# Gate and up products of the routed tiles: weight chunks stationary, tokens moving

### What is the reference?

```python
probs = jax.nn.softmax(x @ router_w.T, axis=-1)
topk_w, sel = jax.lax.top_k(probs, TOPK)                     # TOPK = 2 of 8 experts
combine = (jax.nn.one_hot(sel, E) * topk_w[..., None]).sum(axis=1)
h = jnp.einsum('td,eid->tei', x, w1)                          # 128 -> 512: gate 256, up 256
gate = jax.nn.silu(h[..., :INTER])                            # INTER = 256
y = h[..., INTER:] * gate
out = jnp.einsum('tei,ehi,te->th', y, w2, combine)            # 256 -> 128
```

### Which lines change?

Gate and up are computed transposed: for each of four chunks of 128 hidden units, the chunk of the weights is the stationary operand and the tile's 128 tokens (already transposed) move. The result has hidden units on the partitions, as the down product wants them, so the transposes of the gated values and VectorE's copies of them are gone, and the pipeline is one step shorter. The stationary operand stands at a fixed place: VectorE copies the 512 columns of the tile's expert to one of two buffers, one tile ahead, with the address from registers that VectorE now loads as well. Gate and up have PSUM banks of their own (two each), with a semaphore for each, and the gated values have three buffers.

```diff
-        self.xt_ps, self.hid_ps, self.ht_ps, self.y_ps = bank[0:2], bank[2:4], bank[6:8], bank[4:6]
+        self.xt_ps, self.gate_ps, self.up_ps, self.y_ps = bank[0:2], bank[2:4], bank[6:8], bank[4:6]
...
+        self.w_in = [flat[1][:, 1024 + 4 * P * k:1024 + 4 * P * (k + 1)] for k in range(2)]
...
         def hidden(i):
             pe.wait_ge(self.xt_copied, i + 1)
-            pe.wait_ge(self.wt_copied, 12)
+            pe.wait_ge(self.w_copied, i + 1)
             if i >= 2:
-                pe.wait_ge(self.h_done, i - 1)
-            nc.tensor.matmul(self.hid_ps[i % 2][:, :], self.x_t[i % 2], self.wt[:, bass.ds(offset[i], 4 * P)], start=True,
-                             stop=True).then_inc(self.hid_ready, 1)
-
-        def h_transpose(i):
-            pe.wait_ge(self.h_done, i + 1)
-            if i >= 2:
-                pe.wait_ge(self.ht_copied, i - 1)
-            for t in range(2):
-                mm = nc.tensor.transpose(self.ht_ps[i % 2][:, t * P:(t + 1) * P], self.h[i % 2][:, t * P:(t + 1) * P], pg.ident[:, :])
-            mm.then_inc(self.ht_ready, 1)
+                pe.wait_ge(self.ht_done, i - 1)
+            for t in range(4):
+                ps = (self.gate_ps, self.up_ps)[t // 2][i % 2]
+                mm = nc.tensor.matmul(ps[:, t % 2 * P:(t % 2 + 1) * P], self.w_in[i % 2][:, t * P:(t + 1) * P],
+                                      self.x_t[i % 2], start=True, stop=True)
+                if t % 2:
+                    mm.then_inc(self.up_ready if t == 3 else self.gate_ready, 1)
...
         x_transpose(0)
-        for i in range(self.TILES + 2):
+        for i in range(self.TILES + 1):
             if i + 1 < self.TILES:
                 x_transpose(i + 1)
             if i < self.TILES:
                 hidden(i)
-            if 1 <= i <= self.TILES:
-                h_transpose(i - 1)
-            if i >= 2:
-                output(i - 2)
+            if i:
+                output(i - 1)
...
-                act.wait_ge(self.hid_ready, i + 1)
+                act.wait_ge(self.gate_ready, i + 1)
...
+        offset = self.table_values(self.weight_table, mybir.EngineType.DVE, (NE - 1) * self.WEIGHT)
+        dve.wait_ge(self.wt_copied, 12)
+
+        def copy_w(i):
+            if i >= 2:
+                dve.wait_ge(self.up_ready, i - 1)
+            V.tensor_copy(self.w_in[i % 2], self.wt[:, bass.ds(offset[i], 4 * P)]).then_inc(self.w_copied, 1)
+
         def product(i):
             dve.wait_ge(self.silu_done, i + 1)
-            if i >= 2:
-                dve.wait_ge(self.ht_ready, i - 1)
-            V.tensor_tensor(self.h[i % 2], self.s[i % 2], self.hid_ps[i % 2][:, 2 * P:4 * P], ALU.mult).then_inc(self.h_done, 1)
-
-        def copy_h(i):
-            dve.wait_ge(self.ht_ready, i + 1)
-            if i >= 2:
-                dve.wait_ge(self.y_ready, i - 1)
-            V.tensor_copy(self.ht[i % 2], self.ht_ps[i % 2][:, 0:2 * P]).then_inc(self.ht_copied, 1)
-
-        for i in range(n + 1):
-            if i < n:
-                product(i)
-            if i >= 1:
-                copy_h(i - 1)
+            dve.wait_ge(self.up_ready, i + 1)
+            if i >= self.HID:
+                dve.wait_ge(self.y_ready, i - self.HID + 1)
+            V.tensor_tensor(self.ht[i % self.HID], self.s[i % self.HID], self.up_ps[i % 2][:, 0:2 * P], ALU.mult).then_inc(self.ht_done, 1)
+
+        copy_w(0)
+        for i in range(n):
+            if i + 1 < n:
+                copy_w(i + 1)
+            product(i)
```

More of the change, by code:

```diff
@@ L3003 @@
     TILES = 23
-    IN, OUT = 6, 4
+    IN, OUT, HID = 6, 4, 3
     WEIGHT = 6 * P
@@ L3016, in __init__ @@
             "preloaded shifted exp_done table_ready alibi_done"))
-        (self.xt_ready, self.xt_copied, self.hid_ready, self.silu_done, self.h_done, self.ht_ready, self.ht_copied, self.y_ready,
+        (self.xt_ready, self.xt_copied, self.w_copied, self.gate_ready, self.up_ready, self.silu_done, self.ht_done, self.y_ready,
          self.y_copied) = pg.sems("ex0", (
-            "xt_ready xt_copied hidden_ready silu_done h_done h_transposed ht_copied y_ready y_copied"))
+            "xt_ready xt_copied w_copied gate_ready up_ready silu_done ht_done y_ready y_copied"))
         self.scattered = pg.sems("sc0", "scattered0 scattered1 scattered2 scattered3")
@@ L3044, in late_buffers @@
         flat = [t[:, :, :].rearrange("p h d -> p (h d)") for t in o]
-        self.s, self.h, self.ht = ([flat[0][:, 512 * i + 256 * k:512 * i + 256 * (k + 1)] for k in range(2)] for i in range(3))
+        self.s, self.ht = ([flat[0][:, 768 * i + 256 * k:768 * i + 256 * (k + 1)] for k in range(self.HID)] for i in range(2))
         self.x_in = [flat[1][:, P * k:P * (k + 1)] for k in range(self.IN)]
         self.x_t = [flat[1][:, P * k:P * (k + 1)] for k in range(self.IN, self.IN + 2)]
+        self.w_in = [flat[1][:, 1024 + 4 * P * k:1024 + 4 * P * (k + 1)] for k in range(2)]
         self.y = [self.pg.moe_y_tile[:, k, :] for k in range(self.OUT)]
@@ L3268, in hidden @@
             pe.wait_ge(self.xt_copied, i + 1)
-            pe.wait_ge(self.wt_copied, 12)
+            pe.wait_ge(self.w_copied, i + 1)
             if i >= 2:
-                pe.wait_ge(self.h_done, i - 1)
-            nc.tensor.matmul(self.hid_ps[i % 2][:, :], self.x_t[i % 2], self.wt[:, bass.ds(offset[i], 4 * P)], start=True,
-                             stop=True).then_inc(self.hid_ready, 1)
-        def h_transpose(i):
-            pe.wait_ge(self.h_done, i + 1)
-            if i >= 2:
-                pe.wait_ge(self.ht_copied, i - 1)
-            for t in range(2):
-                mm = nc.tensor.transpose(self.ht_ps[i % 2][:, t * P:(t + 1) * P], self.h[i % 2][:, t * P:(t + 1) * P], pg.ident[:, :])
-            mm.then_inc(self.ht_ready, 1)
+                pe.wait_ge(self.ht_done, i - 1)
[5 more added lines that the diff above has]
+                    mm.then_inc(self.up_ready if t == 3 else self.gate_ready, 1)
         def output(i):
-            pe.wait_ge(self.ht_copied, i + 1)
+            if i == 0:
+                pe.wait_ge(self.wt_copied, 12)
+            pe.wait_ge(self.ht_done, i + 1)
             if i >= 2:
@@ L3287, in output @@
             for t in range(2):
-                mm = nc.tensor.matmul(self.y_ps[i % 2][:, 0:D], self.ht[i % 2][:, t * P:(t + 1) * P],
+                mm = nc.tensor.matmul(self.y_ps[i % 2][:, 0:D], self.ht[i % self.HID][:, t * P:(t + 1) * P],
                                       self.wt[:, bass.ds(offset[i] + (4 + t) * P, P)], start=(t == 0), stop=(t == 1))
@@ L3331, in copy_x @@
             if i >= 2:
-                act.wait_ge(self.hid_ready, i - 1)
+                act.wait_ge(self.up_ready, i - 1)
             nc.scalar.copy(self.x_t[i % 2], self.xt_ps[i % 2][:, 0:P]).then_inc(self.xt_copied, 1)
         copy_x(0)
-        for i in range(self.TILES + 2):
+        for i in range(self.TILES + 1):
             if i + 1 < self.TILES:
@@ L3339, in scalar @@
             if i < self.TILES:
-                act.wait_ge(self.hid_ready, i + 1)
-                if i >= 2:
-                    act.wait_ge(self.h_done, i - 1)
-                nc.scalar.activation(self.s[i % 2], self.hid_ps[i % 2][:, 0:2 * P], ACT.Silu).then_inc(self.silu_done, 1)
-            if i >= 2:
-                self.copy_y(act, nc.scalar.copy, i - 2)
+                act.wait_ge(self.gate_ready, i + 1)
+                if i >= self.HID:
+                    act.wait_ge(self.ht_done, i - self.HID + 1)
+                nc.scalar.activation(self.s[i % self.HID], self.gate_ps[i % 2][:, 0:2 * P], ACT.Silu).then_inc(self.silu_done, 1)
+            if i:
+                self.copy_y(act, nc.scalar.copy, i - 1)
     def copy_y(self, eng, copy, i):
```

### Where does the old version spend its time?

One profiled execution on the slowest core, in us unless ns is written; L12 is line 12 of the kernel. 1 busy time (PEld: TensorE's weight loads), 2 busy tenths in 40 slices (PEclk: granted clock), 3 DMA queues, 4 the chain that ended last, 5 costly groups with the idle time before them and its releaser, 6 DMA issues. The chain is left out here.

```text
span 652.3 us, 12859 instructions
## 1 busy us (share of the span) xinstructions
PE 586.7 (90%) x4660; PEld 471.1 (72%) x4676; DVE 431.3 (66%) x1122; ACT 314.0 (48%) x672; POOL 252.6 (39%) x349
## 2 busy tenths in 40 slices
PE   3978998999988589978999989999998999999998
PEld 2556477888887456665666668888887778888886
DVE  3485755657777734356777665665674877888886
ACT  3586234343433535444444435555544566666653
POOL 3311820465767860164102002443566313443330
PEclk9989989999999879987999999999997999999999
DMA  7601200775100022111000002000020012222001
GB/s 211 152 1 39 71 2 1 280 302 144 63 15 10 32 61 81 52 35 27 2 1 3 3 24 76 1 3 2 20 68 12 1 67 81 82 81 81 33 33 32
DMA packets 35693, 37.25 MB, mean 57 GB/s; under 512 B 8232, under 2 KB 28840, under 8 KB 35632
## 3 DMA queue, kind: packets, MB, share of 16 engines
q1 hardware_dynamic: 34608, 34.34, 17.1%
q0 software_dynamic: 1024, 2.10, 1.1%
HBM read 23.48 MB, written 12.55 MB: 55 GB/s over the span
## 5 line engine op out<-in xcount | busy, mean ns | idle before, releaser
L1607 ACT ACTIVATE sb_shared<-bank 128x512 f32<-128x512 f32 (+1 forms) x64 | 36.0, 595 | 65.0 <-PE bank L1460 65.0
L3583 PE MATMUL bank<-sb_ff_xt_high,sb_ff_low 128*128 128x512 f32 x128 | 50.8, 397 | 0.0
L3583 PE MATMUL bank<-sb_ff_xt_high,sb_ff_high 128*128 128x512 f32 x128 | 50.7, 396 | 0.0
L3583 PE MATMUL bank<-sb_ff_xt_low,sb_ff_high 128*128 128x512 f32 x128 | 50.5, 395 | 0.0
L1687 DVE TENSOR_REDUCE sb_ca_m<-bank 128x4 f32<-128x512 f32 (+1 forms) x56 | 35.5, 676 | 20.1 <-PE bank L1434 20.1
L1731 DVE TENSOR_TENSOR sb_ca_o<-bank,sb_ca_rinv 128x384 f32<-128x384 f32 (+1 forms) x90 | 46.2, 513 | 3.1
L1487 PE MATMUL bank<-sb_c_vo,sb_shared 128*128 128x130 f32 x256 | 37.6, 286 | 5.0 <-DVE sb_ca_o L1731 4.1
L3498 POOL TENSOR_TENSOR sb_ff_low<-sb_ff_gate_up,sb_ff_high 128x1024 fp32r<-128x1024 f32 x8 | 19.1, 2394 | 54.6 <-ACT sb_ff_high L3484 34.5
L1487 PE MATMUL bank<-sb_ca_vo,sb_shared 124*128 124x130 f32 x256 | 35.5, 280 | 3.7 <-DVE sb_ca_o L1731 3.3
L1725 DVE RECIPROCAL sb_ca_rinv<-bank 128x3 f32<-128x3 f32 (+1 forms) x90 | 15.5, 172 | 35.1 <-PE bank L1487 28.6
L1487 PEld LDWEIGHTS bank<-sb_c_vo,sb_shared 128*128 128x128 f32 x256 | 31.6, 190 | 8.5 <-DVE sb_ca_o L1731 6.5
(11 more groups left out here) (502 smaller groups left out, 1652.4 us busy)
## 6 DMA issues: line engine op xcount, KB each, us to landing
moe_x_dram<-sb_ff_wt SPq DMA_DIRECT2D x8, 576.0 KB, 6.4
moe_y_dram<-sb_ff_wt SPq DMA_DIRECT2D x8, 576.0 KB, 7.1
sb_ca_vo<-cw_t_dram SPq DMA_DIRECT2D x8, 512.0 KB, 3.7
sb_c_vo<-in_L_ffn_w_dram SPq DMA_DIRECT2D x8, 256.0 KB, 4.8
sb_ff_gate_up<-in_L_ffn_w_gate_dram SPq DMA_DIRECT2D x8, 256.0 KB, 3.1
sb_ff_gate_up<-in_L_ffn_w_up_dram SPq DMA_DIRECT2D x8, 256.0 KB, 3.6
sb_ff_down<-in_L_ffn_w_down_dram SPq DMA_DIRECT2D x8, 256.0 KB, 4.1
sb_ca_o<-moe_x_dram SPq DMA_DIRECT2D x23, 64.0 KB, 1.8
```

The costliest lines, as they stand in the source:

```text
L1607: nc.scalar.activation(pt[0:KS, c, :], score_bank(j, c)[0:KS, :], ACT.Exp).then_inc(exp_done, 1)
L3583: mm = nc.tensor.matmul(ps[:, :], wp[p][:, g, t * P:(t + 1) * P], xs[xp][:, cols], start=(q == 0), stop=(q == 2))
```

### How long did it take before?

| | |
|---|---|
| time, median of 3 runs | 661.99 us (660.7 to 662.46) |
| the profiled execution: span | 652.3 us |
| busy in the span: TensorE matmul, weight load | 586.7 us (90%), 471.1 us (72%) |
| busy in the span: VectorE, ScalarE, GpSimd | 431.3 us (66%), 314.0 us (48%), 252.6 us (39%) |
| 231 to 270 us, the routed tiles: TensorE matmul, VectorE, ScalarE busy | 38.88, 17.13, 18.32 of 39.00 us |
| the same stretch: granted TensorE clock, share of the DMA engines | 0.94, 0.25 |
| VectorE in the tiles: product L3400, copy of the transposed values L3406 | 421 ns, 418 ns each, 23 of each |
| VectorE copy of 128x512 float32 out of PSUM, L345 | 692 ns each |
| row table written, first tile load issued, first transpose L3265 | 226.18 us, 228.72 us, 230.59 us |
| VectorE's wait before the first product L3400 | 7.38 us |

### What did the forecast say?

TensorE was taken to bound the routed tiles, busy 38.88 of 39.00 us. Tiles give 3.8 us and the drain 1.4, 5.2 in all, kept as 4.8: 657.2 us, range 655.0 to 660.8.

### Faster or slower?

Faster: a run takes 1.3% less time than it did.

The changed kernel takes 654.32 us in the median of 20 executions, where the kernel before takes 661.30 in the median of its 20: 7.0 us less, a ratio of 0.989. With only the faster executions of each kernel counted, those within 1.5% of its fastest, the ratio is 0.9871, with a 95% interval of 0.9837 to 0.9905, or 6 to 11 us. The gain is real, and larger than the forecast of 4.8 us. Single executions of one and the same kernel lie far apart here (646 to 666 us after, 656 to 674 before), and much of this study is about why.

The account below looks back on a forecast made before the run.

Parts of the forecast that it names:

- The tile: Routed tiles, TensorE-bound: 0.45 + 0.11 + 0.90 = 1.46 us a tile, 0.17 less than 1.63; 3.8 us over 22 steps.
- The weight loads: Slower case, short matmuls: 0.09 us of each of six more loads shows, tile 0.33 us more, kernel 669 us; slower: 0.06.
- VectorE: Routed tiles: loses a 0.42 us copy, gets one of at most 0.69; 1.11 us a tile, still under 1.46.
- The drain: Last wide matmul to end of last output's copy: one step shorter, from 4.0 to 2.6 us, 1.4 less.
- The stage as a whole: Routed tiles plus drain: gains of 3.8 and 1.4 us, 5.2 in all, of which 4.8 was kept.
- that the sum ends at the barrier: Barrier after the tiles: both gains, 5.2 us, reach the kernel's end; 4.8 kept.

### Why was the prediction wrong?

The forecast was 657.2 us with a range of 655.0 to 660.8, a gain of 4.8. It measured 654.3 and 7.0. The direction and the mechanism in the tiles were right; the sum put at nothing what TensorE's clock does outside the tiles.

**The tile, right.** I said that TensorE is the limit and that a tile goes from 1.63 to 1.46 us, since the two transposes of the gated values (0.21 us) leave and four narrow matmuls cost 0.04 us more than one wide one. The profile shows 1.45 us. With the transposes and VectorE's copies of them taken out and the old operand order kept, a tile took 1.41 us, and the whole gain within the tile stage was there (the stage is the time from the first token transpose to the first work behind the barrier). Two useless transposes a tile put back into the changed kernel brought its stage, 37.3 to 37.8 us in three profiles, up to 42.3 and 41.4.

**The weight loads, right.** The way to a slower kernel was that loads of weights show beside short matmuls. They don't: the four matmuls stand in the trace as eight records with a load each, which start 0.11 us apart (0.90 us for all), and the loads' 0.97 us lies beneath them. The Trainium skill lists in "TensorE: Matmul & The Clock Gate", section "The mechanism", that weight loads overlap running matmuls only in other rows of the array (it also names a background weight buffer); here loads and matmuls use all 128 rows and overlap all the same, so the rule of the other rows doesn't hold for them, and a background buffer would fit.

**VectorE, right with a bound too high.** I put its new copy of 512 columns at 0.69 us at most, from a copy out of PSUM. It takes 0.42 from SBUF to SBUF. With the copy left out the stage takes 37.6 us, and with the copy made twice 38.4, so VectorE had room to spare. The Trainium skill, "VectorE: DVE Perf Modes", section "What auto-detection actually checks", has a mode of two elements a cycle for a copy with one source where both sides are in SBUF; this case's trace agrees, with 0.42 us for 512 columns there and 0.42 for 256 out of PSUM.

**The drain, right in size, wrong in its reason.** I expected 1.4 us from a pipeline one step shorter; it gave 1.28. But with that step put back alone the drain grew by 0.33 us only. The other 0.95 us, by subtraction, is that the last tile no longer goes through two transposes and a PSUM copy one after the other.

**The stage as a whole, right.** I reckoned 5.2 us (22 steps of 0.17 us are 3.7 and not the 3.8 I wrote, so 5.1) and kept 4.8 without a reason for the 0.4. It measured 4.9 (42.8 to 37.8), and 4.8 when both were run again. That 4.8 was hit so closely is in part luck: the stage of one and the same kernel differs by 0.5 to 0.9 us between profiles. Had the stage been all, the kernel would have come out at 661.3 - 4.9 = 656.4 us, inside the range.

**The step that failed: that the sum ends at the barrier.** "A barrier follows, so both gains reach the end" took the rest of the kernel for unchanged. Its instructions are; its clock is not. With tokens stationary in the tiles, about one execution in five has a mean granted clock of 0.936 or less (25 of 122); with weights stationary none has (0 of 92). In the kernel before, 17 of 92 executions were such, at 672.0 us on the average; the other 75 average 661.3, and the changed kernel 656.0 over 38. So 5.3 us of the difference of means are there without them, close to the stage's 4.9, and 2.0 come from them (663.3 - 661.3). **The main cause of the measured gain is the 4.9 us of the stage, by the going of TensorE's transposes. The 2 us beyond it come with a higher mean clock: executions with a low one are missing in all kernels with the new operand order. What in that order does it isn't shown.** At equal mean clock the changed kernel is 3.9 us faster, and its mean clock, higher by 0.006, is worth the other 3.4 of the 7.3 us between the means. A second pattern goes by the length of the stage: mean clocks of 0.963 and more came in 18 of 87 executions with a stage under 40 us and in 2 of 127 with one over 41.

Where the low clock lies is seen in part. In two of five profiles with tokens stationary TensorE stays at 1.2 GHz for 20 us or more directly behind the barrier, busy 17.0 us of 20, and the part from the barrier to the end takes 5 to 8 us longer (386.4 against 378.4 and 379.0; 383.7 against 378.3). None of nine profiles with weights stationary has that, though in one of the changed kernel the part took 382.7 us with shorter pieces at 1.2 GHz.

What is open: neither of the two profiled executions with the stretch is at 0.936 or less (they have 0.953 and 0.940). That the low executions have it is an estimate from the profiles: the most that was seen at 1.2 GHz without the long stretch is 83.7 us, and 0.936 takes 86. Nor is a long low stretch bound to the old order, for one of 20.5 us lies from 63 us on in profiles of both kernels, with TensorE busy some 18.2 of 20 us, before any instruction that the change touches. Why the operand order should matter isn't known. The tiles keep TensorE busy without a gap either way, 15.00 of 15.00 us with 86 matmul records or with 137. The orders differ in the number and width of matmuls and in the weight loads' share (10.3 against 15.0 us of 15), and no run changed one of these alone. VectorE's copies go with the new order too; with them left out there were 0 low ones of 5, too few to tell. VectorE's register loads can be left aside: with them alone in the kernel before, 3 of 12 were low. The Trainium skill, "TensorE: Matmul & The Clock Gate", section "What's actually happening", has the clock released by TensorE's activity; that a TensorE busy 17.0 of 20 us stays at 1.2 GHz isn't explained by it as busy time is counted in the profile. How the length of the stage acts on the clock wasn't tried beyond counting, and the 3.9 us at equal clock against 4.9 in the stage leave 1 us that the straight line of time over clock doesn't account for.

**The range.** It reached only 2.2 us below the forecast, for a kernel whose single executions lie some 18 us apart, mostly by the clock: in two profiled ones the same instructions ahead of the stage took 230.6 and 244.2 us. The three times of before (660.7 to 662.5) hid that. The measured 654.3 lies 0.7 us under the range, and the kernel before came out 0.7 us lower in 20 executions than in those three. Twenty drawn again at random from the 20 times of the changed kernel have medians from 653.2 to 658.8 us (95%), an estimate of the chance in such a median. So by one such median the time could as well have fallen inside the range; that the gain is more than the stage's 4.9 us rests on all executions together (7.3 us between the means, 5.3 to 9.3 if they are independent).

### What carries over to other kernels?

Where TensorE is busy throughout a pipelined stage, price a change by the pitch between its starts, not by the durations of its records: 1.63 to 1.45 us a tile was predictable to 0.01 us from one tile of the timeline and a group of the same shape elsewhere. Make a product come out in the layout that its consumer wants by swapping the operands, even if it costs a copy on an engine with room: here four matmuls of 128 columns cost 0.04 us more than one of 512. And count the executions: when single runs scatter by the clock, compare the stage in the profile, times at equal granted clock, and how often each kernel falls into a low-clock stretch, since a change can move each of the three.

### What did the hardware show that I had not expected?

- TensorE stayed at 1.2 GHz for 20 us and more though it was busy for most of the time. Directly behind a barrier with 1.1 to 1.2 us of idle time, after a stage without a gap, it was busy 17.0 of 20 us; this came in 2 of 5 profiles of kernels whose preceding stage ran wide matmuls with tokens stationary, and in 0 of 9 with four narrow ones. In another place, 63 us after the start, it was busy 18.2 of 20 us, and kernels of both kinds had it (3 of 14 profiles).
- The same instructions ahead of the stage took 230.6 to 244.2 us in 14 profiled executions, with 23.8 to 58.0 us at 1.2 GHz.
- A float32 copy of 128x512 within SBUF takes VectorE 0.42 us, the one out of PSUM 0.69.
